# First batch of a fused graph kernel: twelve attention score tiles as float32 products of 32 rows, a third PSUM bank and four SBUF places

### Which function is being tuned?

```python
q = (x @ Wq + bq).reshape(b, n, H, HD)      # b 8, n 1024, H 8, HD 32
k = (x @ Wk + bk).reshape(b, n, H, HD)
v = (x @ Wv + bv).reshape(b, n, H, HD)
scores = jnp.einsum('bnhd,bmhd->bhnm', q, k) * scale
scores = jnp.where((adj == 0)[:, None, :, :], -inf, scores)
attn = softmax(scores, axis=-1)
h = jnp.einsum('bhnm,bmhd->bnhd', attn, v).reshape(b, n, d) @ Wo + bo
y = layernorm(h + x) * gamma + beta
...   # then the gated graph layer over adj == 1..4
```

### What does the change do?

In the first batch only: (1) ScalarE writes the projection with its bias as plain float32 (`first_full`), and VectorE makes the high part from it by a copy and the low part by a subtraction. (2) Twelve score tiles (the first eight, and the first four of the second group) are products of 32 rows, in float32, straight from `first_full`, and so wait for no stack; the order of projections, values and tiles on the engines is changed to suit. (3) The first 256 queries are no longer moved to the stack by DMAs of their own. (4) From the tile at place 10 of the order of PSUM use on, score tiles go round three PSUM banks, the third being the two that the projections used. (5) Score tiles go round four SBUF tiles, two of them in `x1`, so that the load of `x1` waits for the last exponential. (6) `first_full` of the second group lies in `turned`; the first load of the transposed adjacency waits for the last direct tile. The rest of the kernel is unchanged, apart from one operand of the flag product at the very end.

```diff
@@ -79,8 +79,18 @@
 
 
 
 FIRST_PARTS = [(0, 1, 0), (0, 1, 1), (0, 0, 0), (0, 0, 1), (1, 0, 0), (1, 0, 1), (1, 1, 0), (1, 1, 1)]
-FIRST_QUERIES = 2 * P
+DIRECT = {u for u, (t, h) in enumerate(ORDER) if u < 2 * GH or (t == 0 and h >= GH)}
+THIRD_BANK_AT = 10
+FIRST_SLOTS = 4
+def first_bank(r):
+    return r % 2 if r < THIRD_BANK_AT else (r - THIRD_BANK_AT) % 3
+FIRST_FORMER = [max([f for f in range(r) if first_bank(f) == first_bank(r)], default=None) for r in range(TILES + 2)]
 
 
 PREPARED = dict(adjn_in0=64, adjn_in1=64, adjt_in0=32, adjt_in1=32, adjt_in2=32, adjt_in3=32, bias_made=8,
@@ -208,6 +218,8 @@
         stage_hi = [[scores[0][:, :].bitcast(F32R), keys_hi], [whole(final, F32R), keys_hi]]
         stage_lo = [[scores[1][:, :].bitcast(F32R), keys_lo], [area(12, 2).bitcast(F32R), keys_lo]]
 
+        first_scores = [scores[0][:, :], scores[1][:, :]] + [x1[:, 4 * e:4 * e + 4, :].rearrange("p t d -> p (t d)") for e in range(2)]
+        first_full = [[area(8, 2), area(10, 2)], [turned[:, e, :, :].rearrange("p c n -> p (c n)") for e in range(NH)]]
         first_hi = [[area(0, 2).bitcast(F32R), area(2, 2).bitcast(F32R)], stage_hi[1]]
         first_lo = [[area(4, 2).bitcast(F32R), area(6, 2).bitcast(F32R)], stage_lo[1]]
 
@@ -227,9 +239,10 @@
 
 
         SP = [ctx.enter_context(nc.psum_tensor(f"SP{i}", [P, N], F32)) for i in range(2)]
-        GB = [ctx.enter_context(nc.psum_tensor(f"GB{i}", [P, HALF], F32)) for i in range(4)]
-        names = """stack_first setup_in late_in wv_in bias_ps setup_made bo_in xT_in x1_in adjn_in0 adjn_in1 adjt_in0 adjt_in1 adjt_in2 adjt_in3
+        GP = [ctx.enter_context(nc.psum_tensor(f"GP{i}", [P, N], F32)) for i in range(2)]
+        GB = [GP[i // 2][:, i % 2 * HALF:(i % 2 + 1) * HALF] for i in range(4)]
+        names = """full_made setup_in late_in wv_in bias_ps setup_made bo_in xT_in x1_in adjn_in0 adjn_in1 adjt_in0 adjt_in1 adjt_in2 adjt_in3
             proj_ps hi_made lo_made stack_moved00 stack_moved01 stack_moved10 stack_moved11 vals_ps vals_sb bias_made edge_made more_read
             score_ps score_sb exp_made shift_ps shift_sb shift_moved0 shift_moved1 recsum_made shift_rounded excess_made excess_exp sum_shifted
             st_ps prob_made prob_masked pv_done att_sb sums_ps sums_sb sums_out rec_in
@@ -291,24 +304,28 @@
             labels = LABELS if general else 1
             past = {} if general else raised(b + 1, max(0, b))
             parts = [(i // 4, i // 2 % 2, i % 2) for i in range(8)] if update else FIRST_PARTS
+            def shift_bank(g):
+                r = (SHIFT_AT, TILES + 1)[g]
+                return SP[r % 2] if update else (SP[0], SP[1], GP[1])[first_bank(r)]
             to_hi, to_lo = (stage_hi, stage_lo) if update else (first_hi, first_lo)
 
             def up(name, n):
                 return past.get(name, 0) + n
 
             def sync_program(sp):
-                def move_part(g, k, cols=slice(0, N), sem=None):
+                def move_part(g, k, cols=slice(0, N)):
 
                     stack = (qst, kst)[k][g]
                     hi, lo = to_hi[g][k], to_lo[g][k]
-                    sem = sem or f"stack_moved{g}{k}"
                     made = 1 + parts.index((g, k, (cols.stop - 1) // HALF))
                     sp.wait_ge(s["hi_made"], up("hi_made", made))
                     sp.wait_ge(s["lo_made"], up("lo_made", made))
                     for h in range(GH):
                         for r, src in ((0, hi), (1, (lo, hi)[k]), (2, (hi, lo)[k])):
                             sp.dma_start(stack[r * HD:(r + 1) * HD, h, cols].bitcast(F32),
-                                         src[h * HD:(h + 1) * HD, cols].bitcast(F32)).then_inc(s[f"{sem}"], 16)
+                                         src[h * HD:(h + 1) * HD, cols].bitcast(F32)).then_inc(s[f"stack_moved{g}{k}"], 16)
 
                 def save_turned(name, dram, rows):
                     sp.wait_ge(s[f"{name}_sb"], up(f"{name}_sb", 1))
@@ -339,6 +356,8 @@
                 def load_adjT(n, i):
                     if i == 0:
                         sp.wait_ge(s["stack_moved11"], up("stack_moved11", PART))
+                    if i == 0 and not update:
+                        sp.wait_ge(s["score_ps"], 1 + max(DIRECT))
                     if i == 1:
                         if update:
                             sp.wait_ge(s["agg_ps"], up("agg_ps", 4))
@@ -363,8 +382,7 @@
                 def first_loads():
 
                     move_part(0, 1)
-                    move_part(0, 0, slice(0, FIRST_QUERIES), "stack_first")
-                    move_part(0, 0, slice(FIRST_QUERIES, N))
+                    move_part(0, 0)
                     load_adj(0, 2)
                     move_part(1, 0, slice(0, HALF))
                     move_part(1, 0, slice(HALF, N))
@@ -393,6 +411,8 @@
                         sp.wait_ge(s["rest_made"], up("rest_made", 0))
                         sp.wait_ge(s["x1_saved"], up("x1_saved", 0))
                         sp.wait_ge(s["x1T_ps"], up("x1T_ps", 0))
+                    else:
+                        sp.wait_ge(s["exp_made"], up("exp_made", 0))
                     sp.dma_start(x1[:, :, :], a["x"][b].rearrange("(t p) d -> p t d", p=P)).then_inc(s["x1_in"], 16)
                     if more_to_come:
                         sp.wait_ge(s["vals_ps"], up("vals_ps", 0))
@@ -482,12 +502,10 @@
                     for u in range(done[0], done[0] + count):
                         t, h = ORDER[u]
                         g, r = h // GH, ring(u)
-                        if u == 0 and not update:
-                            pe.wait_ge(s["stack_first"], PART)
-                            pe.wait_ge(s["stack_moved01"], PART)
-                        if not update and t == FIRST_QUERIES // P and h == 0:
-                            pe.wait_ge(s["stack_moved00"], PART)
-                        if u == 0 and update:
+                        if not update:
+                            first_tile(u, t, g, h % GH, r)
+                            continue
+                        if u == 0:
                             for part in ("00", "01"):
                                 pe.wait_ge(s[f"stack_moved{part}"], up(f"stack_moved{part}", PART))
                         if u == FIRST_G1:
@@ -498,7 +516,7 @@
                                 pe.wait_ge(s["shift_sb"], up("shift_sb", 1))
                             else:
                                 pe.wait_ge(s["score_sb"], up("score_sb", r - 1 - int(r - 2 > SHIFT_AT)))
-                        elif update:
+                        else:
                             pe.wait_ge(s["prob_made"], up("prob_made", PAIRS - 1 + r))
                         for mh in range(NH):
                             last = pe.matmul(SP[r % 2][:, mh * HALF:(mh + 1) * HALF],
@@ -508,13 +526,47 @@
                         last.then_inc(s["score_ps"], 1)
                     done[0] += count
 
+                def first_tile(u, t, g, h, r):
+                    if u in DIRECT:
+                        need = 1 + max(parts.index((g, 1, 1)), parts.index((g, 0, t * P // HALF)))
+                        pe.wait_ge(s["full_made"], need)
+                    elif g == 0 and h == 0 and t == 2:
+                        for part in ("00", "01"):
+                            pe.wait_ge(s[f"stack_moved{part}"], PART)
+                    elif g == 1 and h == 0:
+                        for part in ("10", "11"):
+                            pe.wait_ge(s[f"stack_moved{part}"], PART * (2 - int(part[1])))
+                    wait_former(r)
+                    bank = (SP[0], SP[1], GP[1])[first_bank(r)]
+                    for mh in range(NH):
+                        keys, block = slice(mh * HALF, (mh + 1) * HALF), slice(t * P, (t + 1) * P)
+                        if u in DIRECT:
+                            rows = slice(h * HD, (h + 1) * HD)
+                            last = pe.matmul(bank[:, keys], first_full[g][0][rows, block], first_full[g][1][rows, keys], start=True, stop=True)
+                        else:
+                            last = pe.matmul(bank[:, keys], qst[g][0:KROWS, h, block], kst[g][0:KROWS, h, keys], start=True, stop=True)
+                    last.then_inc(s["score_ps"], 1)
+                def wait_former(r):
+                    former = FIRST_FORMER[r]
+                    if former is None and first_bank(r) == 2:
+                        pe.wait_ge(s["full_made"], len(parts))
+                    if former is None:
+                        return
+                    if former == SHIFT_AT:
+                        pe.wait_ge(s["shift_sb"], 1)
+                    else:
+                        pe.wait_ge(s["score_sb"], former + 1 - int(former > SHIFT_AT))
                 def turn_shift(g):
 
                     if prepare:
                         r = (SHIFT_AT, TILES + 1)[g]
                         pe.wait_ge(s["score_sb"], up("score_sb", r - 1 - g))
```

(53 more changed lines are left out.)

### Where does the old version spend its time?

One profiled execution on the slowest core, in us unless ns is written; L12 is line 12 of the kernel. 1 busy time (PEld: TensorE's weight loads), 2 busy tenths in 40 slices (PEclk: granted clock), 3 DMA queues, 4 the chain that ended last, 5 costly groups with the idle time before them and its releaser, 6 DMA issues. The chain is left out here.

```text
span 1927.4 us, 21894 instructions
## 1 busy us (share of the span) xinstructions
PE 1766.4 (92%) x7373; PEld 833.8 (43%) x7373; DVE 1626.1 (84%) x2456; ACT 1361.8 (71%) x2005; POOL 192.0 (10%) x160
## 2 busy tenths in 40 slices
PE   4769999899999999999998999999999999989894
PEld 2333354443544354443554345443544335543342
DVE  3778898999888988999889998889989998899822
ACT  1777758876788758887688767887588776887421
POOL 0000020110200010110201102100201102011202
PEclk8657999989998999989999999989999899999997
DMA  5622442034422343124420343224430244210000
GB/s 146 176 71 79 93 126 99 24 112 96 122 88 85 92 111 110 45 90 97 133 99 29 111 95 121 79 80 99 115 110 34 93 95 132 98 35 28 17 22 22
DMA packets 71220, 169.03 MB, mean 88 GB/s; under 512 B 14321, under 2 KB 27058, under 8 KB 71090
## 3 DMA queue, kind: packets, MB, share of 16 engines
q1 hardware_dynamic: 66626, 150.83, 26.9%
q0 software_dynamic: 4480, 16.78, 2.5%
HBM read 99.89 MB, written 17.33 MB: 61 GB/s over the span
## 5 line engine op out<-in xcount | busy, mean ns | idle before, releaser
L1053 ACT ACTIVATE scores<-scores,negmax 128x1024 f32<-128x1024 f32 x512 | 585.8, 1145 | 190.1 <-DVE negmax L1347 188.1
L1347 DVE CUSTOM_DVE_ANT_0 scores<-SP,bias 128x1024 f32<-128x1024 f32 x512 | 614.1, 1221 | 92.4 <-PE SP L504 59.3
L1305 DVE TENSOR_TENSOR ground<-ground,edge 128x1024 f32<-128x1024 f32 x512 | 595.2, 1216 | 52.3 <-ACT ground L1031 52.0
L1031 ACT ACTIVATE ground<-SP 128x1024 f32<-128x1024 f32 x512 | 497.2, 1025 | 199.5 <-PE SP L605 194.7
L504 PE MATMUL SP<-kst,qst 96*128 96x512 f32 x1024 | 430.6, 519 | 63.7 <-DVE negmax L1347 47.2
L605 PE MATMUL SP<-qst,kst 97*128 97x512 f32 x1024 | 381.4, 480 | 6.5 <-DVE shift L1365 2.1
L504 PEld LDWEIGHTS SP<-kst,qst 96*128 96x128 f32 x1024 | 189.5, 203 | 242.0 <-DVE negmax L1347 130.9
L605 PEld LDWEIGHTS SP<-qst,kst 97*128 97x128 f32 x1024 | 177.2, 202 | 253.8 <-ACT ground L1031 203.8
L628 PE MATMUL GB<-ground,vals 128*32 128x512 f32 x2048 | 280.7, 621 | 3.0 <-DVE ground L1305 2.7
L1053 ACT ACTIVATION_READ_ACCUMULATOR scores<-scores,negmax 128x1 f32 x512 | 96.1, 188 | 0.0
L1599 POOL TENSOR_SCALAR small<-mv 128x4 f32<-128x4 f32 x16 | 9.7, 605 | 846.3 <-DVE mv L1231 846.3
(11 more groups left out here) (129 smaller groups left out, 1804.4 us busy)
## 6 DMA issues: line engine op xcount, KB each, us to landing
adj_n<-in_adj SPq DMA_DIRECT2D x64, 512.0 KB, 4.1
turned<-in_adjT SPq DMA_DIRECT2D x32, 512.0 KB, 4.3
kst<-adj_t SPq DMA_DIRECT2D x120, 128.0 KB, 2.4
qst<-scores SPq DMA_DIRECT2D x84, 128.0 KB, 2.4
xT<-in_xT SPq DMA_DIRECT2D x8, 1024.0 KB, 7.9
qst<-final SPq DMA_DIRECT2D x128, 64.0 KB, 2.0
adj_t<-in_adjT SPq DMA_DIRECT2D x16, 512.0 KB, 4.6
x1c<-in_adjT SPq DMA_DIRECT2D x16, 512.0 KB, 3.4
```

The costliest lines, as they stand in the source:

```text
L1031: act.activation(probs[q % PSLOTS][:, 2 * hp:2 * hp + 2, :], SP[p % 2][:, :].rearrange("p (h n) -> p h n", h=2), ACT.Exp).then_inc(s["prob ...
L1053: act.activation(scores[u % SLOTS][:, :], scores[u % SLOTS][:, :], ACT.Exp, scale=-1.0, bias=negmax[:, h, t:t + 1], accum_out=rowsum[:, h, ...
L1305: dve.tensor_tensor(tile, tile, bc(edge[:, t, j % NH * HALF:(j % NH + 1) * HALF], [P, 2, HALF]), ALU.min).then_inc(s["prob_masked"], 1)
L1347: dve.tensor_tensor_reduce(out=scores[u % SLOTS][:, :], in0=SP[ring(u) % 2][:, :], in1=bias[t % BIAS_SLOTS][:, :], scale=-1.0, scalar=-NEG ...
```

### How fast was the old version?

| | us |
|---|---|
| time, median of 3 runs | 1929.34 |
| lowest and highest run | 1928.73, 1929.93 |
| the profiled execution's own time | 1928.91 |
| its span | 1927.4 |

### What did the forecast say?

The first batch's stage was taken as bounded by DMAs filling the stacks, then by TensorE at half clock. A 14 us head start plus 4 us from bank and places made 18 us: 1911 us, range 1901 to 1921.

### What happened to the run time?

Faster: a run takes 1.1% less time than it did.

| | before | after |
|---|---|---|
| median, us | 1929.63 | 1908.03 |
| lowest and highest | 1928.73, 1930.7 | 1905.75, 1911.96 |
| profiled execution, us | 1928.91 | 1909.26 |
| its span | 1927.4 | 1907.7 |

The ratio is 0.9891, 95% interval 0.9878 to 0.9904: 21.0 us faster (18.5 to 23.5). The runs after spread more, over 6.2 us.

The account below looks back on a forecast made before the run.

Parts of the forecast that it names:

- head start at the 16th score tile: First batch's own stage: 16 tiles done at about 63 us where there were eight, some eight tiles ahead, 14 us.
- faster passage of the tiles after it: First batch's stage, remaining 48 tiles: third bank and four places remove most VectorE waits, 82 us rather than 86, 4 us.
- That the start was bounded by the DMAs into the stacks, and that the first tile could go at about 20 us: First batch's start: TensorE empty 14.53 us until the first score tile at 35.51 us; the change moves it to about 20.
- That a direct tile costs 1.9 us at full clock, and twelve of them some 12 us more than stacked ones: TensorE, first batch: 1.9 us against about 0.9 stacked; twelve cost some 12 us more, mostly in time that was empty.
- That 16 tiles would be done at 63 us, eight ahead, for 14 us: First batch's stage, work laid out in order: 16 tiles at about 63 us where eight were, 8 x 1.8 = 14 us.
- the assumption of full clock: TensorE, early tiles: a float32 product of 512 columns is two records of 0.46 us, so a direct tile takes 1.9 us.
- That TensorE at half clock bounds the tiles that follow, at 1.7 us each, so that the last 48 take 82 us rather than 86: First batch's stage after its start: 0.83 us a product, 1.7 us a tile of two, stays; fewer VectorE waits give 4 us.
- the mis-sized term: Third bank and four places, remaining 48 tiles of the first batch's stage: most VectorE waits gone, 4 us gained.
- That the rest shifts with the stage: All after the first batch's stage: it is serial with that stage, which ends near 145 us, so the sum is 18 us.
- The way to the other side, direct tiles at half clock throughout: First batch's direct tiles: 3.7 us each, TensorE behind at the sixteenth tile, time near 1940 us; chance of slower 0.06.

### Why the time was right, and why two of its terms were not

The prediction of 1911 us, a gain of 18, held the measured 1908.03 us and 21.0 us in its range, but by two terms that missed in opposite directions, and that their sum came so near was luck. A head start at the 16th score tile was put at 14 us and measured 7.4 us; a faster passage of the tiles after it was put at 4 us and measured 13.9 us. The main cause of the measured gain is room between the engines, not the early start: the third PSUM bank and the four SBUF places alone, with the late start kept, made the kernel 17.8 us faster (ratio 0.9908, 0.9888 to 0.9928); the direct tiles alone (twelve score tiles computed straight from the plain float32 projection, with the new split and order that go with them, on two banks and two places), 8.9 us (0.9954, 0.9939 to 0.9968).

Two points of each trace tell the two parts from each other: when VectorE takes up the 16th of the 64 score tiles, and when the first turned product (the first of the next stage) begins. Both in us:

| kernel | 16th tile taken up | from there to the turned products |
|---|---|---|
| before | 72.63 | 86.3 |
| third bank and four places alone | 72.60 | 71.1 |
| direct tiles alone | 66.50 | 87.1 |
| direct tiles and third bank | 65.78 | 85.7 |
| direct tiles and four places | 64.53 | 77.4 |
| after, all three | 65.19 | 72.4 |

- **That the start was bounded by the DMAs into the stacks, and that the first tile could go at about 20 us:** right. It went at 19.84 us instead of 35.51.
- **That a direct tile costs 1.9 us at full clock, and twelve of them some 12 us more than stacked ones:** the first is right, 1.98 us for one alone. The second came out near, for two reasons that were not foreseen and that offset each other. Direct tiles of two heads issued in a row run side by side, eight records (two tiles) in 1.99 us; and two of the tiles met a lower clock and took 3.78 and 2.25 us. All twelve took 19.9 us by their records, where twelve stacked tiles at 0.73 us would take 8.8.
- **That 16 tiles would be done at 63 us, eight ahead, for 14 us:** missed. VectorE took up the 13th tile at 60.19 us and the 16th at 65.19 us, where before it took up the 8th at 60.79 and the 11th at 65.74: five ahead. The 16th was done at 66.3 us, 3.4 us late, and the step that failed there was the assumption of full clock. The granted clock was 0.74 from 20 to 40 us, and two projections and two direct tiles from 28.94 to 41.6 us took 3.07, 3.78, 3.78 and 2.25 us instead of 1.98 each, 5.0 us more, which is enough for the delay; no run tested it. VectorE, which makes the low parts of the projections between its tiles in program order, sat idle for 4.71 us before 32.77 us and for 5.13 us before 40.19 us until the projections came. The other half of the miss is in the kernel before: there the tiles from the 8th to the 16th followed each other every 1.48 us (60.79 to 72.63 us), not every 1.8, so that to be eight tiles ahead would have been worth less than 14 us. The measured worth of the early start alone is 8.9 us, 5.3 us in the trace.
- **That TensorE at half clock bounds the tiles that follow, at 1.7 us each, so that the last 48 take 82 us rather than 86:** wrong, and the mis-sized term (4 us for bank and places) hangs on it. Counted as in the table, they took 86.3 us before, as put down, but 72.4 us after, at nearly the same granted clock (0.50 and 0.51). The 24 products in 20 us were taken for 0.83 us of work each, when part of the distance between their starts was waiting. The records of before have 1.22 us for a tile of two products at the half clock, and TensorE was busy 13.70 of those 20 us. VectorE (1.22 us and a read of the accumulator, 1.14 us apart when tiles follow each other) and ScalarE (1.13 us apart) need as much. Three engines of nearly equal cost with two places between each pair wait for each other in turn. Over the stretch in the table's last column VectorE was busy 69.7 of 86.3 us before and 67.9 of 72.4 us after, 81% and 94%: its own work, tiles and masks, hardly changed, and the waits went. So 72 us is near what VectorE's work alone allows. Bank and places on top of the direct tiles were worth 12 us, 8.9 to 21.0, and the direct tiles on top of bank and places 3.2 us, 17.8 to 21.0, with intervals that overlap, and 6.1 us in the traces (turned products from 143.7 and 137.6 us).
- **Which of the rooms did it:** mainly the SBUF places. With the direct tiles and the third bank but two places the kernel took 1921.18 us, no better than with neither (1921.01 us); with four places but no third bank 1913.46 us; with both 1908.03 us. The third bank pays only where the places are there, 4.3 us in the trace (turned products from 141.9 and 137.6 us) and about as much by the times, where the intervals overlap. The runs fit a plain order of waits: with two places VectorE may not write until the exponential of two tiles before is through, whatever lies ready in PSUM. With three banks and two places VectorE waited 8.5 us for that between 60 and 140 us, with four places not at all.
- **That the rest shifts with the stage:** right, 21.3 us at the first turned product and 19.7 us at the end of the same execution.
- **The way to the other side, direct tiles at half clock throughout:** it happened for ten of the forty microseconds (about 30 to 40 us), and cost part of the head start, not the sign.

### What carries over to other kernels?

Before a stage is put down to one engine, divide the window's busy time by its count (13.70 us by 24 products is 0.57 us each, not 0.83), and look for idle times, in brackets in a timeline, that pass from engine to engine; the distance between starts says what a tile costs only where nothing waits. The sign was that the engines of a chain needed nearly the same time for a tile (1.22 us on TensorE, 1.14 on VectorE and 1.13 on ScalarE) while VectorE and ScalarE were only 84 and 85% busy in the window (16.76 and 16.93 us of 20 before). There, more places at the hand-overs were worth more than an earlier start. Which hand-over matters has to be tried: here a PSUM bank ahead of a full ring of SBUF places gave nothing that the times show.

### What did the runs show of the hardware?

Products of 32 rows in different row strips and different PSUM banks ran at the same time. The timeline after, where the 13th and 14th tile follow each other, lines picked:

```profile
58.17 0.69 PE L546 MATMUL GP<-turned 32*128 32x512 f32 x1
58.19 0.69 PE L546 MATMUL SP<-turned 32*128 32x512 f32 x1
58.71 0.59 PE L546 MATMUL GP<-turned 32*128 32x512 f32 x1
58.72 0.59 PE L546 MATMUL SP<-turned 32*128 32x512 f32 x1
```

The second tile's records start 10 to 20 ns after the first's, and the last of the eight ended 2.0 us after the first began, so two tiles took as long as one does. The Trainium skill, page TensorE: Matmul & The Clock Gate, states in its section on packing small matmuls that several small matmuls can run concurrently in different tiles of the array, and in its table on why this matters for kernels that matmuls of 32 rows do so when each lies in a row group of its own, and that one of 32 rows alone takes the same time as one of 128. The trace agrees with both: a lone direct tile has four records in 1.98 us, and the projection of 128 rows four in 1.99 us. The change uses this only where tiles stand in pairs, since projections of 128 rows lie between the others.

The clock fell to half while TensorE was at work: from 21.75 us to 30 us it had one idle stretch, of 1.41 us before 27.06 us, yet at about 30 us four records of one form grew from 1.98 to 3.78 us, and at about 40 us they went back. Before, the records from 35.5 to about 39 us were slow too (a projection took 3.62 us), but there 14.53 us of idling went ahead. What set the fall after was not tested.
